# A GIN layer of a graph network: bias moved to ScalarE, a subtraction moved from GpSimd to VectorE, deeper gathers, and TensorE's order of work changed

### Which function is being tuned?

```python
def _gin_conv(x, edge_index, Wa, ba, Wb, bb):
    src, dst = (edge_index[0], edge_index[1])
    agg = jax.ops.segment_sum(x[src], dst, num_segments=x.shape[0])
    h = x + agg
    h = jnp.maximum(h @ Wa + ba, 0.0)
    return h @ Wb + bb

def _L0_gnn_ref(x, edge_index, W1a, b1a, W1b, b1b, W2a, b2a, W2b, b2b):
    h = jnp.maximum(_gin_conv(x, edge_index, W1a, b1a, W1b, b1b), 0.0)
    return _gin_conv(h, edge_index, W2a, b2a, W2b, b2b)      # 256 -> 256 -> 128 features

h = jnp.maximum(_layernorm(x, axis=-1), 0.0)
x = x + _L0_gnn_ref(h, edge_index, ...)
h = jnp.maximum(_layernorm(x, axis=-1), 0.0)
x = x + _L1_gnn_ref(h, edge_index, ...)                      # two GCN layers
```

### Which lines change?

All of it is in `gin_second`, apart from the loading of one bias.

- The bias `b2a` is no longer added by a matmul into `psA`. ScalarE adds it as it applies the relu, into a new full-precision tile `act_f`; a second ScalarE instruction copies that into `at_hi`, and VectorE's `at_lo` is `act_f - at_hi`, both from SBUF, one step later than before.
- `gat_lo`, the low part of the gathered rows, is made by VectorE and not by GpSimd.
- The gathered rows have four buffers where they had two, and GpSimd issues the gathers two tiles earlier.
- The small VectorE operations of the layer norm, and its square root on ScalarE, are done once for two tiles.
- TensorE's step begins with the sums of tile s+1, and the hidden layer of tile s comes behind it. The loops' bodies hold four steps on GpSimd, VectorE and ScalarE.

```diff
-for _name, _n in (("b1b", DH), ("b1a", DH), ("b2a", DH)):
+for _name, _n in (("b1b", DH), ("b1a", DH)):
...
+            "b2a": sb("b2a_sb", [P, 2]),
...
+                    (c["b2a"][:, 0:1], given["b2a"][0:P].rearrange("(p o) -> p o", o=1)),
+                    (c["b2a"][:, 1:2], given["b2a"][P:DH].rearrange("(p o) -> p o", o=1)),
...
         own = sb("own", [P, 2, T, DH])
-        gat = sb("gat", [P, 2, W, DH])
+        K = 4
+        gat = sb("gat", [P, K, W, DH])
         gat_hi, gat_lo = sb("gat_hi", [P, 2, W, DH], F32R), sb("gat_lo", [P, 2, W, DH], F32R)
-        ix = sb("ix", [P, 2, W], I32)
+        ix = sb("ix", [P, K, W], I32)
         hot = sb("hot", [P, 2, W, T, WP[0]], F32R)
         ht_hi, ht_lo = sb("ht_hi", [P, 2, 2, R], F32R), sb("ht_lo", [P, 2, 2, R], F32R)
+        act_f = sb("act_f", [P, 2, 2, R])
...
-                        if live(s - 3):
-                            hold(sp, normed, s - 2, c["sp_passed"])
-                            sp.dma_start(node_rows(g1, s - 3, D), flat(hn[:, q, :, :])).then_inc(g_stored[q], 16)
-                    run_pipeline(sp, sh, step, -3, S + 2)
+                        if live(s - 4):
+                            hold(sp, normed, s - 3, c["sp_passed"])
+                            sp.dma_start(node_rows(g1, s - 4, D), flat(hn[:, p, :, :])).then_inc(g_stored[p], 16)
+                    run_pipeline(sp, sh, step, -3, S + 3)
                 load_own(sp, sh, c, h1, tables["sum256"], body)
...
-                    q = 1 - p
-                    if live(s + 3):
+                    r = (p + 5) % K
+                    if live(s + 5):
                         if live(s + 1):
                             hold(pool, gath_lo, s + 2, c["pool_passed"])
-                        pool.tensor_copy(ix[:, q, :], c["idx"][:, ds((s + 3) * W, W)]).then_inc(ix_ready, 1)
-                        hold(pool, ix_ready, s + 4, c["pool_passed"])
+                        pool.tensor_copy(ix[:, r, :], c["idx"][:, ds((s + 5) * W, W)]).then_inc(ix_ready, 1)
+                        hold(pool, ix_ready, s + 6, c["pool_passed"])
                         for w in range(W):
-                            pool.indirect_dma_start(gat[:, q, w, :], None, h1,
-                                                    bass.IndirectOffsetOnAxis(ap=ix[:, q, w:w + 1], axis=0)
-                                                    ).then_inc(gath_loaded[q], 16)
-                    if live(s + 2):
-                        hold(pool, gath_hi, s + 3, c["pool_passed"])
-                        if live(s):
-                            hold(pool, t_done, (s + 1) * 2, c["pool_passed"])
-                        pool.tensor_tensor(gat_lo[:, p, :, :], gat[:, p, :, :], f32(gat_hi[:, p, :, :]),
-                                           ALU.subtract).then_inc(gath_lo, 1)
-                run_pipeline(pool, sh, step, -3, S)
+                            pool.indirect_dma_start(gat[:, r, w, :], None, h1,
+                                                    bass.IndirectOffsetOnAxis(ap=ix[:, r, w:w + 1], axis=0)
+                                                    ).then_inc(gath_loaded[r], 16)
+                run_pipeline(pool, sh, step, -5, S, K)
 
             @block.vector
             def _(dve):
                 def step(s, p):
-                    q = 1 - p
+                    r, p, q = (p + 2) % K, p % 2, (p + 1) % 2
 
                     def one_hot(w):
...
-                    if live(s - 3):
-                        n = s - 3
-                        for t in range(T):
-                            nc.vector.bn_stats(st[:, q, t, :], xs[:, q, t, :]).then_inc(small_done, 1)
-                        dve.wait_ge(small_done, n * 10 + 4)
-                        nc.vector.tensor_tensor(mdif[:, q, :], st[:, q, :, 1], st[:, q, :, 4], ALU.subtract).then_inc(small_done, 1)
-                        nc.vector.tensor_tensor(vsum[:, q, :], st[:, q, :, 2], st[:, q, :, 5], ALU.add).then_inc(small_done, 1)
-                        nc.vector.tensor_tensor(msum[:, q, :], st[:, q, :, 1], st[:, q, :, 4], ALU.add).then_inc(small_done, 1)
-                        dve.wait_ge(small_done, n * 10 + 5)
-                        nc.vector.scalar_tensor_tensor(out=msq[:, q, :], in0=mdif[:, q, :], scalar=0.25, in1=mdif[:, q, :],
+                    if live(s - 1):
+                        for m in range(2):
+                            dve.wait_ge(a_hi, s * 2 + (m - 1))
+                            nc.vector.tensor_tensor(at_lo[:, q, m, :], act_f[:, q, m, :], f32(at_hi[:, q, m, :]),
+                                                    ALU.subtract).then_inc(a_lo, 1)
+                    if p == 0 and live(s - 4):
+                        n = s - 4
+                        dve.wait_ge(small_done, n * 7 + 8)
+                        nc.vector.tensor_tensor(mdif[:, :, :], st[:, :, :, 1], st[:, :, :, 4], ALU.subtract).then_inc(small_done, 1)
+                        nc.vector.tensor_tensor(vsum[:, :, :], st[:, :, :, 2], st[:, :, :, 5], ALU.add).then_inc(small_done, 1)
+                        nc.vector.tensor_tensor(msum[:, :, :], st[:, :, :, 1], st[:, :, :, 4], ALU.add).then_inc(small_done, 1)
+                        dve.wait_ge(small_done, n * 7 + 9)
+                        nc.vector.scalar_tensor_tensor(out=msq[:, :, :], in0=mdif[:, :, :], scalar=0.25, in1=mdif[:, :, :],
                                                        op0=ALU.mult, op1=ALU.mult).then_inc(small_done, 1)
-                        dve.wait_ge(small_done, n * 10 + 8)
-                        nc.vector.scalar_tensor_tensor(out=var[:, q, :], in0=vsum[:, q, :], scalar=1.0 / D, in1=msq[:, q, :],
-                                                       op0=ALU.mult, op1=ALU.add).then_inc(var_ready, 1)
+                        dve.wait_ge(small_done, n * 7 + 12)
+                        nc.vector.scalar_tensor_tensor(out=var[:, :, :], in0=vsum[:, :, :], scalar=1.0 / D, in1=msq[:, :, :],
+                                                       op0=ALU.mult, op1=ALU.add).then_inc(var_ready, 2)
                     one_hot(0)
-                    if live(s - 3):
-
-                        dve.wait_ge(dev_ready, n + 1)
-                        nc.vector.reciprocal(rstd[:, q, :], dev[:, q, :]).then_inc(small_done, 1)
-                        dve.wait_ge(small_done, n * 10 + 9)
-                        nc.vector.tensor_tensor(scale[:, q, :], rstd[:, q, :], c["rsdeg"][:, ds(n * T, T)],
+                    one_hot(1)
+                    if p == 0 and live(s - 4):
+                        dve.wait_ge(dev_ready, n + 2)
+                        if live(s - 6):
+                            dve.wait_ge(normed, s - 4)
+                        nc.vector.reciprocal(rstd[:, :, :], dev[:, :, :]).then_inc(small_done, 1)
+                        dve.wait_ge(small_done, n * 7 + 13)
+                        nc.vector.tensor_tensor(flat(scale[:, :, :]), flat(rstd[:, :, :]), c["rsdeg"][:, ds(n * T, 2 * T)],
                                                 ALU.mult).then_inc(small_done, 1)
-                        dve.wait_ge(small_done, n * 10 + 10)
-                        nc.vector.scalar_tensor_tensor(out=shift[:, q, :], in0=msum[:, q, :], scalar=-0.5, in1=scale[:, q, :],
-                                                       op0=ALU.mult, op1=ALU.mult).then_inc(scale_ready, 1)
-                    one_hot(1)
-                    if live(s):
-                        for m in range(2):
-                            dve.wait_ge(a_hi, s * 2 + (m + 1))
-                            nc.vector.scalar_tensor_tensor(out=at_lo[:, p, m, :], in0=psA[m][:, :], scalar=0.0,
-                                                           in1=f32(at_hi[:, p, m, :]), op0=ALU.max,
-                                                           op1=ALU.subtract).then_inc(a_lo, 1)
+                        dve.wait_ge(small_done, n * 7 + 14)
+                        nc.vector.scalar_tensor_tensor(out=shift[:, :, :], in0=msum[:, :, :], scalar=-0.5, in1=scale[:, :, :],
+                                                       op0=ALU.mult, op1=ALU.mult).then_inc(scale_ready, 2)
                     one_hot(2)
                     if live(s + 1):
                         for k in range(2):
                             dve.wait_ge(t_hi, (s + 1) * 2 + (k + 1))
                             nc.vector.tensor_tensor(ht_lo[:, q, k, :], psT[k][:, :], f32(ht_hi[:, q, k, :]),
                                                     ALU.subtract).then_inc(t_lo, 1)
+                    if live(s + 2):
+                        dve.wait_ge(gath_hi, s + 3)
+                        nc.vector.tensor_tensor(gat_lo[:, p, :, :], gat[:, r, :, :], f32(gat_hi[:, p, :, :]),
+                                                ALU.subtract).then_inc(gath_lo, 1)
                     if live(s - 2):
...
                         dve.wait_ge(x_ready, s - 1)
-                run_pipeline(dve, sh, step, -2, S + 2)
+                        for t in range(T):
```

(81 more changed lines are left out.)

### What did one profiled run look like?

How to read it: one execution, slowest core, us unless ns; L and a number is a source line. 1 busy time by engine, 2 the same in 40 slices (tenths; PEclk the granted TensorE clock), 3 DMA queues, 4 the chain that set the end, 5 groups by cost and what they waited for, 6 DMA issues and landing times. The chain is left out here.

```text
span 4234.8 us, 105817 instructions
## 1 busy us (share of the span) xinstructions
PE 3882.6 (92%) x25348; PEld 3260.5 (77%) x25348; DVE 3564.6 (84%) x12046; ACT 2378.1 (56%) x5695; POOL 2553.4 (60%) x2803
## 2 busy tenths in 40 slices
PE   2899999999999899999999999997989987988888
PEld 2788888888888677777777777776777776777777
DVE  6899999999999699999999999997566655888877
ACT  0566666666666566666666666665555555222222
POOL 4444444444444566666666666664777776777776
PEclk9999999999999999999999999999999999999999
DMA  1344444444444576766767667665777776999998
GB/s 29 125 154 149 152 149 149 149 153 150 152 149 150 164 217 222 222 219 222 220 217 224 220 216 224 220 216 187 212 220 218 220 216 198 295 291 292 294 292 272
DMA packets 391763, 851.04 MB, mean 201 GB/s; under 512 B 70240, under 2 KB 71654, under 8 KB 391684
## 3 DMA queue, kind: packets, MB, share of 16 engines
q1 hardware_dynamic: 310664, 667.95, 45.5%
q0 software_dynamic: 79360, 181.48, 18.1%
q10 hardware_dynamic: 1692, 1.06, 0.1%
HBM read 542.09 MB, written 308.51 MB: 201 GB/s over the span
## 5 line engine op out<-in xcount | busy, mean ns | idle before, releaser
L1455 POOL DMA_INDIRECT c_gat<-g_rows,c_ix x980 | 953.7, 973 | 344.4 <-issue 263.0
L1477 DVE SCALAR_TENSOR_TENSOR c_v<-c_psZ,rsdeg,bg_sb 128x128 f32<-128x128 f32 x1568 | 441.3, 344 | 371.3 <-PE c_psZ L1540 360.1
L1217 POOL DMA_INDIRECT b_gat<-h,b_ix x588 | 563.9, 959 | 278.9 <-POOL b_ix L1214 153.3
L1004 POOL DMA_INDIRECT a_xg<-in_x_dram,a_ix x588 | 559.3, 951 | 278.3 <-POOL a_ix L1001 153.3
L1532 PE MATMUL c_psT<-c_hot,c_gat 128*128 128x364 f32 (+5 forms) x2352 | 609.6, 394 | 0.0
L1504 ACT ACTIVATE c_sums<-c_psT 128x512 f32<-128x512 f32 x392 | 234.1, 597 | 650.3 <-PE c_psT L1532 650.3
L1087 ACT ACTIVATE a_xn<-a_xg,a_nmr,a_rstd 128x128 f32<-128x128 f32 x784 | 323.5, 483 | 366.4 <-DVE a_rstd L1050 366.4
L1532 PEld LDWEIGHTS c_psT<-c_hot,c_gat 128*128 128x128 f32 x2352 | 414.6, 190 | 131.6 <-issue 74.4
L47 PE MATMUL a_psB<-w_hi,a_at_lo 128*128 128x256 f32 x1568 | 505.8, 323 | 0.0
L1224 POOL TENSOR_TENSOR b_gat_lo<-b_gat,b_gat_hi 128x768 fp32r<-128x768 f32 x196 | 360.9, 1841 | 221.7 <-ACT b_gat_hi L1301 221.2
L48 PE MATMUL a_psB<-w_lo,a_at_hi 128*128 128x256 f32 x1568 | 438.1, 279 | 0.0
(11 more groups left out here) (179 smaller groups left out, 10717.7 us busy)
## 6 DMA issues: line engine op xcount, KB each, us to landing
h<-a_hout SPq DMA_DIRECT2D x196, 512.0 KB, 2.9
b_own<-h SPq DMA_DIRECT2D x196, 512.0 KB, 4.1
c_own<-g_rows SPq DMA_DIRECT2D x392, 256.0 KB
x<-b_xs SPq DMA_DIRECT2D x196, 256.0 KB, 2.4
g_rows<-b_hn SPq DMA_DIRECT2D x196, 256.0 KB
g_rows<-c_res SPq DMA_DIRECT2D x196, 256.0 KB
c_xs<-x SPq DMA_DIRECT2D x196, 256.0 KB
a_xg<-in_x_dram SPq DMA_DIRECT2D x195, 256.0 KB, 3.6
```

The source lines that it names most:

```text
L1004: pool.indirect_dma_start(xg[:, q, T + w, :], None, x, bass.IndirectOffsetOnAxis(ap=ix[:, q, w:w + 1], axis=0)).then_inc(gath_loaded[q], 16)
L1217: pool.indirect_dma_start(gat[:, q, w, :], None, h1, bass.IndirectOffsetOnAxis(ap=ix[:, q, w:w + 1], axis=0)).then_inc(gath_loaded[q], 16)
L1455: pool.indirect_dma_start(gat[:, p // 2, k, :], None, g, bass.IndirectOffsetOnAxis(ap=ix[:, here, w:w + 1], axis=0)).then_inc(gath_loaded[ ...
L1477: ins = nc.vector.scalar_tensor_tensor(out=v[:, p, t, :], in0=psZ[p][:, t * D:(t + 1) * D], scalar=c["rsdeg"][:, ds(s * T + t, 1)], in1=bi ...
```

### How fast was the old version?

| | before |
|---|---|
| time, median of 3 executions | 4243.48 us (4238.19 to 4244.61) |
| the profiled execution: its time, its span | 4236.8 us, 4234.8 us |
| granted TensorE clock, mean | 0.993 |
| TensorE matmul busy | 3882.6 us (92%) |
| VectorE busy | 3564.6 us (84%) |
| GpSimd busy | 2553.4 us (60%) |
| ScalarE busy | 2378.1 us (56%) |
| mean DMA rate | 201 GB/s |

### Faster or slower?

Run time went down by 4.1%.

The changed kernel takes 4068.07 us (median of 4 executions, 4064.53 to 4068.11), against 4242.67 us for the kernel before, measured beside it: a ratio of 0.9588, 95% interval 0.9571 to 0.9604. That is 174.6 us, or 4.1%, faster.

A forecast was written before the change was run, and what follows sets the result against it. VectorE set the pace before; TensorE was to become the limit. From 7.67 to 6.87 us a tile, 0.8 us over 196 tiles is 157 us, less about 4 for fill and drain: 4090 us, 8 times in 10 between 4055 and 4155.

The forecast's parts named there:

- VectorE sets the pace; its mdif is a stall behind GpSimd; without it -1.36 us a tile: Second GIN layer: VectorE, 93% busy, sets the pace; mdif, stalled behind GpSimd's b_gat_lo, falls from 1.52 to 0.16 us.
- The subtraction costs VectorE 0.95 us: Second GIN layer, VectorE: taking over the subtraction of 768 columns adds an estimated 0.95 us a tile.
- VectorE's list shrinks to about 6.6 us a tile: Second GIN layer, VectorE: mdif -1.36, halved small norm operations -0.65, subtraction +0.95 leave about 6.6 us a tile.
- TensorE becomes the limit, at 6.75 us a tile: Second GIN layer, TensorE: without two bias matmuls (0.45) and a wait (about 0.45), 7.67 becomes 6.75 us, the new limit.
- Three lists so close together cost a further 0.12 us a tile: 6.87: Second GIN layer: TensorE, VectorE and ScalarE lists stand close, so 6.87 us a tile where TensorE alone allows 6.75.
- ScalarE gets 1.15 us more, to 6.1 us a tile: Second GIN layer, ScalarE: from 5.0 us a tile, two copies add some 1.15, half a square root goes: about 6.1.
- The new order gives `b_ht_lo` the whole hidden layer to arrive in: Second GIN layer, TensorE: with the new order, VectorE's b_ht_lo, waited for 0.45 us, has the whole hidden layer to arrive.
- A longer fill and drain give back about 4 us, and the other layers keep their time: Ends of the second GIN layer: longer fill and drain give back about 4 us; other layers keep their time.
- DMA rises to about 0.78 of its time: Second GIN layer, DMA: its busy share would rise from 0.70 to about 0.78.
- The strongest way to end slower was a closed ring through ScalarE: Second GIN layer: ScalarE's list with its waits closes a 7.8 us cycle; with subtractions colliding, 4265 us; no chance given.
- VectorE's subtractions may collide with GpSimd's issue of gathers: Second GIN layer: VectorE's two-operand subtractions collide with GpSimd's gather issue, part of the 4265 us case; no chance given.

### Why was the prediction right, and where it was off?

**The main cause.** GpSimd's subtraction of 768 columns held VectorE up in every tile, by 1.5 us in the mean, while VectorE's full list set the pace of the layer. The operations it held up are tiny ones of the layer norm, on four elements: `mdif` lasted 1.51 us in the mean and lasts 0.17 without the subtraction, `vsum` behind it 0.32 and 0.16. Over 700 us each of GpSimd's 91 subtractions held up one of the two, which ended with it to within 0.03 us. Moving the subtraction to VectorE alone, for 0.95 us of VectorE's time, took the kernel from 4238.4 to 4138.4 us, 100 of the 174.6 us; putting it back on GpSimd in the changed kernel cost 169 us (4237.1); and adding a subtraction of the same size on GpSimd on data that nobody reads, to the kernel whose real one VectorE does, cost 185 us (4323.5). The Trainium skill says in "SBUF — State Buffer", section "Who interferes with whom", that a VectorE instruction with two SBUF inputs contends with a GpSimd instruction that reads SBUF; the ports that they share are an exclusive lock, and the one that doesn't get it is fully blocked. The traces agree: `mdif` has two SBUF inputs and ends where the subtraction ends.

**The second part of the gain.** Once VectorE's list is short enough, TensorE runs back to back, and its own work is the period. With the bias matmuls that is 7.2 us a tile, without them 6.8: putting them back in the changed kernel cost 74 us (4141.9). Changing only the order of TensorE's, ScalarE's and VectorE's lists gave nothing (4237.8 against 4238.4). The order, the norm for two tiles at once and the gather buffers together, with `act_f` and its copy, gave nothing either while the bias matmuls held TensorE at 7.2 us a tile (4141.9 against 4138.4). But they are what makes the bias move pay: with the subtraction and the bias moved and nothing else, the kernel took 4218.9 us, 80 more than with the subtraction alone. Which of order, norm and gather buffers does that was not separated; the trace points to the order on ScalarE, where four instructions stood ahead of the copy of the sums.

The steps of the prediction, one by one:

- *VectorE sets the pace; its mdif is a stall behind GpSimd; without it -1.36 us a tile.* Right: `mdif` went from 1.52 (median) to 0.17 us. Another 0.16 us a tile of the same stall lay on `vsum` and was not counted.
- *The subtraction costs VectorE 0.95 us.* Right: 0.949 us.
- *VectorE's list shrinks to about 6.6 us a tile.* Too high: VectorE is busy 89% of 6.82 us, about 6.0. The savings were taken off the whole period of 7.67 us, of which VectorE was busy only 93%.
- *TensorE becomes the limit, at 6.75 us a tile.* Right in kind; it runs at 6.82 with no idle time. The terms, 7.67 less twice 0.45, give 6.77. The two bias matmuls were counted at 0.45 us and are worth 0.38 us in the time and 0.41 in the timeline. TensorE's wait was counted at 0.45 from one tile; with the subtraction moved and nothing else the period fell by 0.51 us, from 7.73 to 7.22.
- *Three lists so close together cost a further 0.12 us a tile: 6.87.* This step failed. TensorE waited for nothing in steady state, and the lists of VectorE (6.0) and ScalarE (6.4) were not that close to its 6.82. The layer's mean of 7.73 us a tile fell by 0.92, where 0.80 was counted, and over 196 tiles that is the 22 us between the forecast of 4090 and the measured 4068.1. The 0.07 us by which TensorE's own work was put too low is made up by the start, taken as 7.67 where the layer's mean was 7.73: two small errors that cancel by luck.
- *ScalarE gets 1.15 us more, to 6.1 us a tile.* Too low: it is 93% busy, 6.4 us. The relu with a bias tile takes 0.68 us where the one without takes 0.59, and the copy 0.62. It has the fullest list behind TensorE, 0.45 us shorter.
- *The new order gives `b_ht_lo` the whole hidden layer to arrive in.* TensorE no longer waits for it, but the new order by itself gave no time: the wait stayed (27.6 us in 700, where it had been 32.4).
- *A longer fill and drain give back about 4 us, and the other layers keep their time.* The drain gave back 5.2, and the two GCN layers took 5.4 us more, for a reason that stays open. The medians of the two kernels lie 6.1 us further apart than the profiled executions do, which hides nearly all of this.
- *DMA rises to about 0.78 of its time.* Right: 0.79.
- *The strongest way to end slower was a closed ring through ScalarE.* It didn't come here, but in the kernel with the two moves alone the trace shows one, and the period is 7.66 us.
- *VectorE's subtractions may collide with GpSimd's issue of gathers.* They do, and from 1800 to 2500 us nothing waits for it: over the layer the issue's mean went from 0.96 to 1.08 us, on an engine that then waits 200 us of 700 for VectorE.

### What carries over to other kernels?

Where an operation on a few elements lasts microseconds, look at what the other engine ends at that instant: the work to move is then the other engine's, and the busiest engine can gain from taking it over. Work that is taken off the engine with the longest list pays only if no wait on others takes its place, and work that is added to a less busy engine must stand behind what the others wait for; a share of 66% busy is no room if the instruction lands in a ring (4218.9 us against 4138.4 here). Where the lists leave TensorE no wait, as here, its own work is the period, with no reserve on top.

### What was not expected of the hardware?

- A one-hot, a VectorE instruction with a single SBUF tile read (f16) and an SBUF write, is held up by GpSimd's subtraction like the ones with two: 2.57 us against 0.31. Operations with one side in PSUM (`b_ht_lo`, 2 in 1.28 us) are not. The Trainium skill, in "SBUF — State Buffer", section "Who interferes with whom", counts `tensor_scalar` among the operations that can enter a two-port mode and so contend; the trace agrees.
- The record of a stalled VectorE instruction can begin ahead of the subtraction's own. The one-hot of 0.31 us is recorded from 1999.86 us, the subtraction from 2000.45, and yet the one-hot ends with the subtraction. In the kernel before, the stalled `mdif` and `vsum` start up to 0.36 us behind it.
- GpSimd's issue of an indirect DMA is held up by a VectorE subtraction with both inputs in SBUF: 1.44 us against 0.97.
- The bf16 matmul of the bias shows its successor starting 0.04 us behind it, but that one then takes 0.42 us to the next start, so that the pair takes 0.46 us.
